# First attention of an eight-core kernel: softmax sums on POOL by halving additions, gate products issued with the token transposes, value fold moved beside the key fold

## The diff under test

In the batch pipeline the sum over the 8 exponentials leaves DVE: POOL adds 4 columns to 4, 2 to 2 and 1 to 1, each step waiting for the one before, and DVE only takes the reciprocal. POOL's multiplication of batch b now stands behind the split of weights in step b. The products of the tokens with the gate, which followed the scores of each batch, are issued in the stage that turns the tokens: pairs of batches behind the second, third and fourth pair of transposes, the last two batches behind the loop, with 6 filler products after them and 2 instead of 4 fillers behind each of the batches 2 to 7. The value summaries follow the key summaries, and the value fold stands behind the query fold ahead of all scores, where it stood behind the scores of batch 1. `vo` is turned one step earlier.

```diff
--- before.py
+++ after.py
@@ -134,12 +134,13 @@
     gate, gate_scale, bo_share = sb("gate", [P, E0]), sb("gate_scale", [P, NT]), sb("bo_share", [P, 1])
     wide = [P, TT * H0, CH]
     s = [x[:].rearrange("p t (h c) -> p (t h) c", c=CH) for x in xn]
-    peak, total = ring("peak", RING, wide[:2]), ring("total", RING, wide[:2])
+    peak, total = ring("peak", RING, wide[:2]), ring("total", 2, wide[:2])
+    by_four, by_two = sb("by_four", wide[:2] + [4])[:], sb("by_two", wide[:2] + [2])[:]
     attnT = [x[:].rearrange("p t d -> p (t d)") for x in (p.Y, p.x4)]
     own_xn, mask_b = p.x4T[:].rearrange("p (t d) -> p t d", t=TT), sb("mask_b", [P, T], BF16)
     S = {k: p.sem(f"front_{k}") for k in (
         "ballast", "gate_summed", "gate_ready", "masks", "var1", "guess1", "normed", "turned", "copied", "summed", "averaged", "own_low", "rooted", "zeroed", "projected", "placed", "wq_folded",
-        "qk_folded", "vo_folded", "qk", "voT", "vo_turned", "vo", "scored", "shifted", "exped", "inverted", "divided", "attn_turned", "attnT", "out",
+        "qk_folded", "vo_folded", "qk", "voT", "vo_turned", "vo", "scored", "shifted", "exped", "totaled", "inverted", "divided", "attn_turned", "attnT", "out",
         "added", "own_var", "own_guess", "own_normed", "own_turned", "own_high", "var2", "guess2", "dve", "act", "gated")}
     x_loaded = [p.sem(f"x_loaded{b}") for b in range(B)]
     fold = latent_operands(p)
@@ -177,13 +178,28 @@
             g.tensor_copy(p.ident_b[:, :], p.ident[:, :])
             g.tensor_copy(mask_b[:, :], p.chunk_mask[:, :]).then_inc(S["masks"], 1)
 
+            def divide(b):
+
+                pool.wait_ge(S["inverted"], b + 1)
+                g.tensor_tensor(s[b % RING], s[b % RING], total[b % 2][:, :].unsqueeze(2).to_broadcast(wide), ALU.mult).then_inc(S["divided"], 1)
+
+            def add_up(b):
+
+                pool.wait_ge(S["exped"], b + 1)
+                terms = s[b % RING]
+                for i, (width, out) in enumerate(((4, by_four), (2, by_two), (1, total[b % 2][:].unsqueeze(2)))):
+                    g.tensor_tensor(out, terms[:, :, 0:width], terms[:, :, width:2 * width], ALU.add).then_inc(S["totaled"], 1)
+                    pool.wait_ge(S["totaled"], 3 * b + i + 1)
+                    terms = out
+
             for b in range(B):
-                r = b % RING
-                pool.wait_ge(S["inverted"], b + 1)
-                g.tensor_tensor(s[r], s[r], total[r][:, :].unsqueeze(2).to_broadcast(wide), ALU.mult).then_inc(S["divided"], 1)
+                if b:
+                    divide(b - 1)
+                add_up(b)
                 p.split["low"](pool, b)
                 if b % 2 and b // 2 < fold["swaps"]:
                     fold["swap"](pool, b // 2)
+            divide(B - 1)
             pool.wait_ge(S["added"], OWN + 1)
             g.tensor_copy(p.XB[:], p.X[:, own, :])
             g.tensor_copy(p.expert_of[:], p.expert_rows[:])
@@ -201,6 +217,7 @@
 
             def gate_products(b):
 
+                pe.wait_ge(S["copied"], b + 1)
                 if b == 0:
                     pe.wait_ge(S["gate_ready"], 1)
                 for t in range(TT):
@@ -215,7 +232,13 @@
                 for t in range(TT):
                     last = nc.tensor.transpose(bank[TURN[b % len(TURN)]][:, t * P:(t + 1) * P], x[:, t, :], p.ident[:, :])
                 last.then_inc(S["turned"], 1)
-                p.keep_running(bank[VALUES], 4)
+                p.keep_running(bank[VALUES], 4 if b < GROUP else 2)
+                if b % GROUP == GROUP - 1 and b >= 2 * GROUP - 1:
+                    for turned in range(b - 2 * GROUP + 1, b - GROUP + 1):
+                        gate_products(turned)
+            for b in range(B - GROUP, B):
+                gate_products(b)
+            p.keep_running(bank[VALUES], 6)
             pe.wait_ge(p.weights_loaded, 16 * len(p.weights_a))
             quarter = lambda banks, j: bank[banks[j // 4]][:, j % 4 * P:j % 4 * P + P]
 
@@ -227,12 +250,12 @@
             pe.wait_ge(S["averaged"], 1)
 
             summaries("wk", KEYS)
+            summaries("wv", VALUES)
             pe.wait_ge(S["wq_folded"], 1)
             pe.wait_ge(S["placed"], 1)
             for j in range(PAIRS):
                 last = nc.tensor.matmul(quarter(QK, j), w["wqT"][:, j, :], w["kbd"][:, j, :], start=True, stop=True)
             last.then_inc(S["qk_folded"], 1)
-            summaries("wv", VALUES)
 
             def fold_values():
                 pe.wait_ge(S["placed"], 2)
@@ -252,7 +275,6 @@
                 for t in range(TT):
                     last = nc.tensor.matmul(o[:, t * P:(t + 1) * P], tokens(b, t), qk[:, b, :], start=False, stop=(t == TT - 1))
                 last.then_inc(S["scored"], 1)
-                gate_products(b)
 
             def turn_values():
 
@@ -286,12 +308,11 @@
                     last = nc.tensor.matmul(bank[OUT[b % 2]][:, t * P:(t + 1) * P], tokens, vo[:, b, :], start=True, stop=True)
                 last.then_inc(S["out"], 1)
 
+            fold_values()
             for n in range(B + DEEP):
                 if n < B:
                     score(n)
                 if n == 1:
-                    fold_values()
-                if n == 2:
                     turn_values()
                 if n >= DEEP:
                     attend(n - DEEP)
@@ -364,13 +385,12 @@
                     last = a(vo[:, 4 * n:4 * n + 4, :], bank[VO_TURN[n]][:, :].rearrange("p (b d) -> p b d", b=4), ACT.Copy)
                 last.then_inc(S["vo"], 1)
 
+            take_values_back()
             for n in range(B + DEEP):
                 if n < B:
                     act.wait_ge(S["shifted"], n + 1)
                     a(s[n % RING], s[n % RING], ACT.Exp, scale=HD0 ** -0.5).then_inc(S["exped"], 1)
                 if n == 1:
-                    take_values_back()
-                if n == 2:
                     take_values()
                 b = n - DEEP + 1
                 if 0 <= b < B:
@@ -470,6 +490,7 @@
                 last.then_inc(S["placed"], 1)
 
             place(0, bank[KEYS], w["bk"], kbd4)
+            place(1, bank[VALUES], w["bv"], vbd4)
             dve.wait_ge(S["qk_folded"], 1)
             v.tensor_copy(qk_by_pair[:, :, 4:8, :], by_batch(QK[1])).then_inc(S["qk"], 1)
 
@@ -484,10 +505,8 @@
 
             def invert(b):
 
-                r = b % RING
-                dve.wait_ge(S["exped"], b + 1)
-                c.link(v.tensor_reduce(total[r][:, :], s[r], AX, ALU.add))
-                v.reciprocal(total[r][:, :], total[r][:, :]).then_inc(S["inverted"], 1)
+                dve.wait_ge(S["totaled"], 3 * (b + 1))
+                v.reciprocal(total[b % 2][:, :], total[b % 2][:, :]).then_inc(S["inverted"], 1)
 
             def add(b):
 
@@ -500,8 +519,6 @@
             for n in range(B + DEEP):
                 if n < B:
                     shift(n)
-                if n == 0:
-                    place(1, bank[VALUES], w["bv"], vbd4)
                 if 1 <= n <= B:
                     invert(n - 1)
                 if n >= DEEP:
```

## The computation

```python
def _L0_attn_ref(x, Wq, bq, Wk, bk, Wv, bv, Wo, bo):      # x: 8 x 512 x 128, HEADS, HEAD_DIM = 16, 64, STRIDE = CHUNK = 64
    ...
    summary = ((end_sum - prev_sum) / jnp.maximum(lengths, 1.0)).astype(x.dtype)      # 8 chunk means for each batch
    q = (x @ Wq + bq).reshape(b, t, HEADS, HEAD_DIM).transpose(0, 2, 1, 3)
    k = (summary @ Wk + bk).reshape(b, -1, HEADS, HEAD_DIM).transpose(0, 2, 1, 3)
    v = (summary @ Wv + bv).reshape(b, -1, HEADS, HEAD_DIM).transpose(0, 2, 1, 3)
    ...
    scores = jnp.where(allowed[None, None], scores, -jnp.inf)
    attn = jax.nn.softmax(scores, axis=-1)                # over the 8 chunks
    out = jnp.einsum('bhtc,bhcd->bhtd', attn, v)
    ...
    return out @ Wo + bo

x = x + _L0_attn_ref(_layernorm(x, axis=-1), ...)         # the stage that the change touches
x = x + _L0_ffn_ref(_layernorm(x, axis=-1), ...)          # gate logits of all tokens, 20 Sinkhorn iterations, 8 experts
x = x + _L1_attn_ref(_layernorm(x, axis=-1), ...)
x = x + _L1_ffn_ref(_layernorm(x, axis=-1), ...)
```

## The kernel as it stood

| | us |
|---|---|
| time, median of 3 runs | 337.79 (337.57 to 340.7) |
| span of the profiled execution, slowest core | 336.9 (cores: 330.5 to 336.9) |
| DVE busy in the span | 223.4 (66%) |
| PE busy in the span | 268.4 (80%) |
| POOL busy in the span | 65.8 (20%) |

### Its profile

How to read it: one execution, slowest core, us unless ns; L and a number is a source line. 1 busy time by engine, 2 the same in 40 slices (tenths; PEclk the granted TensorE clock), 3 DMA queues, 4 the chain that set the end, 5 groups by cost and what they waited for, 6 DMA issues and landing times. The chain is left out here.

```text
span 336.9 us, 4277 instructions; the slowest of 8 cores (330.5 to 336.9 us)
## 1 busy us (share of the span) xinstructions
PE 268.4 (80%) x1413; PEld 178.0 (53%) x1413; DVE 223.4 (66%) x616; ACT 127.7 (38%) x242; POOL 65.8 (20%) x74
## 2 busy tenths in 40 slices
PE   8876898999966667878799999675887998976840
PEld 3343798988743434545457664343554555433440
DVE  2677244799983998989878654594896562035751
ACT  1298016444521324343453223220125457714310
POOL 2100006245700570000000000057432211100200
PEclk9999678999999699999999999997897999979795
DMA  6988994000000000000000000047667000000001
GB/s 181 316 168 228 252 330 169 2 0 3 0 0 1 0 2 1 0 0 0 2 0 2 0 2 0 1 105 162 140 158 173 17 2 4 1 2 0 0 1 37
DMA packets 15547, 20.74 MB, mean 62 GB/s; under 512 B 3584, under 2 KB 9744, under 8 KB 15520
## 3 DMA queue, kind: packets, MB, share of 16 engines
q1 hardware_dynamic: 14160, 18.98, 21.2%
q10 hardware_dynamic: 1360, 1.45, 1.8%
HBM read 13.80 MB, written 0.26 MB: 42 GB/s over the span
## 5 line engine op out<-in xcount | busy, mean ns | idle before, releaser
L90 PE MATMUL bank<-ballast 128*128 128x512 bf16 x146 | 37.9, 413 | 1.4 <-POOL ballast L173 1.4
L807 PE MATMUL bank<-XT_high,own_w_high 128*128 128x512 f32 x64 | 35.3, 552 | 3.2 <-PEq L157 3.2
L869 ACT ACTIVATE own_ffn_silu<-bank 128x512 f32<-128x512 f32 x32 | 18.7, 597 | 44.7 <-PE bank L807 44.7
L1330 DVE TENSOR_REDUCE own_la_latent_peak<-bank 128x1 f32<-128x512 f32 (+3 forms) x44 | 26.8, 637 | 12.0 <-PE bank L1177 11.5
L817 PE MATMUL bank<-own_ffn_product,own_w_raw 128*128 128x512 f32 x64 | 33.8, 614 | 0.1
L1289 ACT ACTIVATE own_la_prob<-bank 128x512 f32<-128x512 f32 (+1 forms) x44 | 23.2, 559 | 16.2 <-PE bank L1199 10.5
L930 DVE TENSOR_TENSOR own_ffn_product<-own_ffn_silu,bank 128x512 f32<-128x512 f32 x32 | 21.7, 682 | 11.4 <-DVE XB L917 5.7
L1174 PE MATMUL bank<-own_la_stack 96*128 96x512 f32 (+3 forms) x64 | 21.0, 403 | 7.3 <-DMA own_la_stack<-own_la_parts 5.5
L90 PEld LDWEIGHTS bank<-ballast 128*128 128x128 bf16 x146 | 15.2, 106 | 20.0 <-issue 6.9
L807 PE MATMUL bank<-XT_high,own_w_low 128*128 128x512 f32 x64 | 25.7, 401 | 0.0
L807 PE MATMUL bank<-XT_low,own_w_high 128*128 128x512 f32 x64 | 25.5, 399 | 0.0
(11 more groups left out here) (322 smaller groups left out, 580.1 us busy)
## 6 DMA issues: line engine op xcount, KB each, us to landing
own_w_raw<-in_ffn_w SPq DMA_DIRECT2D x8, 768.0 KB, 15.9
own_la_stack<-own_la_parts SPq DMA_DIRECT2D x20, 128.0 KB, 2.6
own_la_stack<-Z SPq DMA_DIRECT2D x20, 128.0 KB, 2.4
X<-in_x SPq DMA_DIRECT2D x8, 256.0 KB, 6.8
w_wqT<-in_wqT SPq DMA_DIRECT2D x1, 512.0 KB, 7.0
w_wk<-in_wk SPq DMA_DIRECT2D x1, 512.0 KB, 5.9
w_wv<-in_wv SPq DMA_DIRECT2D x1, 512.0 KB, 7.3
w_wo<-in_wo SPq DMA_DIRECT2D x1, 512.0 KB, 7.8
```

Source lines behind the costliest of these rows:

```text
L90: self.nc.tensor.matmul(bank[:, :], self.ballast[:, 0:P], self.ballast[:, :], start=True, stop=True)
L807: last = nc.tensor.matmul(o[:, :], matrix[of_weight][:, e, c * P:(c + 1) * P], p.XT_parts[of_token][:, :], start=(i == 0), stop=(i == len( ...
L869: a(silu[n % 2][:, :], bank[n % PAIRS_UP * 2][:, :], ACT.Silu).then_inc(S["silued"], 1)
L1330: v.tensor_reduce(peak[:, heads[0]:heads[0] + n, t], bank[banks[j % len(banks)]][:, 0:n * nk].rearrange("p (h k) -> p h k", h=n), AX, ALU. ...
```

## On the chip

Run time went up by 2.6%.

The changed kernel took 346.86 us (median of 4 runs, 346.37 to 347.53) where the kernel before took 337.79 us: a ratio of 1.0262 with a 95% interval of 1.0223 to 1.03. It is about 9 us slower. Some executions of these kernels are slower throughout, with a lower clock on one die or on both, and the times and ratios of this document leave them out, so that some kernels are left with one to three times.

The account below looks back on a forecast made before the run. DVE and an early stall bound the kernel before, POOL after: batches 30 us, weight swaps 4 us, gaps 2 us, last division near 85 us instead of 89 us. Gaining 4 to 5 us gives 333.0 us, range 329.0 to 337.5 us.

Parts of the forecast that it names:

- The head: Before the first scores: PE without gaps runs the query fold in 2 us, value summaries in 1.8 us; first scores near 45 us.
- The added work ahead of the key summaries: Turning stage on PE: four batches' gate products (3.8 us) and six fillers delay the key summaries by about 3.4 us.
- The pipeline: Batches in `front`: DVE loses a 0.67 us sum per batch, POOL becomes the bound; `front` ends 4 to 5 us earlier.
- first addition 5 us earlier: First residual addition: values folded before the scores, first attention waits for its softmax alone; near 58 us instead of 63 us.
- the 4.8 us gain of the forecast: Whole kernel: about 4 to 5 us gained at the end of `front` and passed on, giving 333.0 us.
- 36 us from its first addition to its last division: POOL in the pipeline: eight batches 30 us, weight swaps 4 us, gaps 2 us, from about 48.7 us to near 85 us.
- the way to 341 us: Rival on POOL: chained small additions cost 2.3 us a batch, late key summaries show; 0.09 for slower by over 1%.
- The later stages: After `front`: a serial chain that passes on the gain of about 4 to 5 us.

## Review

### Why the prediction was wrong

The prediction was 333.0 us, in a range of 329.0 to 337.5 us, with 9% for slower; measured were 346.9 us against 337.8 us. The main cause is PE's granted clock: with the gate products and half the fillers in the turning stage, four of the eight cores ran the stretch from about 28 to 52 us at the lower level, 0.50 of full speed, and their first score came at 55.9 to 57.1 us instead of 42.5 to 45.0 us. With one filler product added behind each of the 32 gate products, the clock stayed at 1.00 on every core from 24 to 48 us, and the kernel was as fast as before (ratio 0.9977, 0.9915 to 1.0039), though PE had 26 more fillers to do, about 6 us by the 1.46 us that six of them take at full clock.

1. **The head: "PE then has no gap there, so the query fold should run at the full granted clock", first scores near 45 us. This step failed.** I took a PE without gaps for a PE at full clock. In the changed kernel PE was recorded busy for every microsecond from 28 to 52 us on the slowest core, and the clock was 0.50 throughout. The query fold took 3.30 us, not 2 us; the value summaries 3.62 us, not 1.8 us; and four batches' gate products 6.83 us, not 3.8 us. The sizes were right for a full clock: with 4 fillers behind every batch, on a core that kept 1.00, the query fold took 2.02 us and the four batches' gate products 3.63 us. Waits of PE do not explain the early fall: on the slowest core PE had no gap over 0.45 us from 21 to 28 us, where a core of the kernel before had gaps of 1.32 and 0.98 us and kept 1.00. The profile models where a product ends, so recorded busy time is no proof that PE worked at its peak.

   The Trainium skill, page "TensorE: Matmul & The Clock Gate", section "Why this matters for your kernels", advises keeping TensorE busy without a break to get the full clock, and against idle gaps if it is to be kept. The trace from 28 to 52 us, with PE recorded busy throughout and the clock at 0.50, does not fit the first, and there the measurement decides. A fall later in the kernel, 1.1 us behind a wait of PE of 2.82 us with the turning stage put back, is in line with the second, though another core of that execution waited 2.81 us and kept its clock.

2. **What takes the clock.** With 4 fillers behind every batch again and the gate products left where the change put them, all cores had 1.00 from 24 to 32 us, the key summaries started at 37.2 to 38.8 us, and the kernel took 339.8 us in a single run (338.1 to 342.2 us for the kernel before on that chip). With the gate products back in the pipeline and the fillers still thinned, four cores fell before 28 us but were back at 1.00 by 34 us, the key summaries started at 33.3 to 34.7 us everywhere, and the times were 335.9 to 340.2 us. With either half alone, at least seven of the eight cores had their first score by 47 us. Together they put the first score of the slowest core at 56.8 us, 12.1 us later than the 44.7 us of a core that ran the same instructions and 12 fillers more at full clock. With the gate products there, two cores that fell at about 29 us were back at 1.00 after 3.4 us, so they do not always hold the clock down. Why the two together can is not shown by these runs; what they show is that it stayed at 0.50 through the 8-column products, the fillers left beside them and the 64-column summaries that follow, and that with a filler behind each product it never fell there.

3. **The cost of the new turning stage, by subtraction.** Gate products and thinned fillers together, and nothing else, made the kernel before 3.1% slower (1.3% to 4.9%). Taken back out of the changed kernel, they left it at 1.006 of before instead of 1.0262. Both say that this part makes the loss, or nearly all of it.

4. **The added work ahead of the key summaries: predicted 3.4 us of delay. Right where the clock held.** With 4 fillers behind every batch they started at 37.2 to 38.8 us, before at 33.3 to 34.5 us, which is 3.4 us between the middle cores. In the changed kernel they started at 37.4 to 45.5 us.

5. **The pipeline: predicted 4 to 5 us shorter at the end, first addition 5 us earlier. Near, but it did not reach the total.** From the first score to the end of the stage it took 53.8 us before (middle of the cores) and 50.2 us after, 3.6 us less. The first residual addition came 18.9 us after the first score before (63.06 - 44.19) and 14.7 us after it now (71.49 - 56.84). PE's stall for ACT's copy of `vo`, the folded output weights, is gone. The late head ate this gain, and more. Even with the clock held in the head, by a filler behind each gate product, nothing was left of it: the first score came 1.9 us later than before (45.3 us instead of 43.3 us, middle of the cores), the pipeline took 51.8 us, 2.0 us less than before, and the kernel was level. So the 4.8 us gain of the forecast was not there without the fall either.

6. **POOL: predicted 1.4 us for the three additions, and 36 us from its first addition to its last division. Right, at 1.42 us and 37.0 us.** POOL is busy for 33.7 us of these 37.0 us. Moved alone, the sums gave 336.8 and 339.7 us on a chip where the kernel before took 336.9 to 338.4 us: no gain that could be seen, and none of the loss. The prediction named POOL as the way to 341 us; the way to 347 us was another.

7. **A second fall of the clock, also not in the sum.** The changed kernel has it on every core, at 0.50 for 6.8 to 13.6 us between 66.9 and 85.6 us; from 60 to 100 us its mean clock is 0.83 to 0.91, where the kernel before had 0.96 to 1.00. What it can cost shows with the gate products and fillers put back where they were, where the kernel was still 0.6% slower than before: two cores that kept 1.00 from 58 to 91 us took 50.3 us for the pipeline, two with 10.3 us of it took 55.1 us, and two with 17 us of it took 58.4 us. On the slowest core there the clock fell 1.1 us after PE had waited 2.82 us for the normalised tokens of its own batch; but another core waited 2.81 us and did not fall. In the kernel before this wait was 0.4 to 0.7 us, with POOL's sums alone 1.1 us at most and without a fall from 67 to 94 us, with the new turning stage alone 1.6 to 2.3 us. So the sums alone do not open this fall. The early value fold was never moved alone, and what brings the fall is left open.

8. **The later stages "pass it on". Right.** The last core ended the stage 7.5 us later than before (107.3 us instead of 99.8 us), and the longest span was 8.5 us longer.

### What to carry to other kernels

A change that takes fillers out of PE's list, or puts many products with few columns into it, has to be priced at both levels of the granted clock, also where PE never idles; a row of busy time does not tell which level it will be. On the slowest core PE was recorded busy for 3.04 us of the 4 from 28 to 32 us at a clock of 1.00 before the change, and for all 4 at 0.50 after it. Look at the clock of every core: before the change all eight agreed at the first score within 2.5 us, after it they were 11.2 us apart, and an eight-core time is that of the unluckiest. Work moved off a pipeline can be free there and still cost on the way to it.

### What the runs showed of the hardware

- The granted clock stayed at 0.50 for 24 us on end while PE was recorded busy in all of them, first with 8-column products of 128x128 weights, transposes and two fillers a batch, then with six fillers and the 64-column summaries. With a 128x512 filler behind each such product it was 1.00 on all cores from 24 to 48 us.
- The same program gave two different heads in one execution: four cores fell before 28 us and stayed at 0.50 beyond 52 us; the others fell between 28.8 and 36.1 us, for 3.4 to 13.6 us at a time, and had their first score up to 11 us earlier.
- With the thinned fillers alone, the clock of the four cores that fell before 28 us was back after 6.9 us; with the 8-column products there too, after 27.3 us.
- POOL and DVE on the same kind of work: POOL's subtraction of 128x512 took 1.27 us, DVE's (`XT_low`) 0.69 us. The Trainium skill, "GPSIMD Engine Reference", section "Performance versus the Vector engine", gives 1.96 for that ratio from a larger addition; the trace, with 1.84, agrees roughly.
